# The last two downward products of a two-layer transformer on one core: ring banks, and a last tile-by-tile finish

### Which function is being tuned?

```python
# second layer; x is (8, 256, 256), MLP = 1024, 16 heads of 64
mod = silu(c) @ W_mod + b_mod
sh_msa, sc_msa, g_msa, sh_mlp, sc_mlp, g_mlp = split(mod, 6)
x = x + g_msa * attention(modulate(layernorm(x), sh_msa, sc_msa))   # ends in @ W_out + b_out
x = x + g_mlp * (gelu(modulate(layernorm(x), sh_mlp, sc_mlp) @ W1 + b1) @ W2 + b2)
```

### Which lines change?

The downward product of pass 14 goes into a ring bank, so it waits no longer for the gated projection of pass 15 to leave R. The four transposes that turn pass 15's normed tokens are issued within it, after 12 of its 16 products. The downward product of pass 15 takes one ring bank for each token tile, and the products of the first tile wait for Gelu's results two at a time. Each tile is gated, added to X by VectorE (not by GpSimd) and stored with a transfer of its own, 128 KB each. The other passes keep their order.

```diff
+LAST = PASSES - 1
@@ tensor: hidden
                 if n >= NB and i == 0:
                     bank, full = R, hid_full.sem
-                    pe.wait_ge(dng_ok.sem, dng_ok.at(n - 1, 1))
+                    if n < LAST:
+                        pe.wait_ge(dng_ok.sem, dng_ok.at(n - 1, 1))
+                    else:
+                        pe.wait_ge(pjg_ok.sem, pjg_ok.at(n, 1))
@@ tensor: down_second keeps passes 8 to 13
-                    pe.wait_ge(pjg_ok.sem, pjg_ok.at(min(n + 1, PASSES - 1), 1))
+                    pe.wait_ge(pjg_ok.sem, pjg_ok.at(n + 1, 1))
+            def down_beside(n, m):
+                pe.wait_ge(a_ok.sem, a_ok.at(n, 4))
+                bank, full = claim(pe, "dn", n)
+                for t in range(TT):
+                    for k in range(HID[1]):
+                        if (t, k) == (TT - 1, HID[1] // 2):
+                            turned("h2T", m, xn2, xn2_ok)
+                        ins = mm(bank[:, t * D:(t + 1) * D], hact[:, k, t * P:(t + 1) * P], w2[1][:, k, :], start=(k == 0), stop=(k == HID[1] - 1))
+                ins.then_inc(full, 1)
+
+            def down_last(n):
+                for t in range(TT):
+                    bank, full = claim(pe, "dn", n, t)
+                    for k in range(HID[1]):
+                        if t == 0 and k % 2 == 0:
+                            pe.wait_ge(a_ok.sem, a_ok.at(n, k // 2 + 1))
+                        ins = mm(bank[:, 0:D], hact[:, k, t * P:(t + 1) * P], w2[1][:, k, :], start=(k == 0), stop=(k == HID[1] - 1))
+                    ins.then_inc(full, 1)
@@ tensor: loop
                     if u in (3, 4):
                         for m in second(d):
-                            down_second(m, u - 3)
+                            if m < LAST - 1:
+                                down_second(m, u - 3)
+                            elif u == 3 and m < LAST:
+                                down_beside(m, b)
+                            elif u == 3:
+                                down_last(m)
...
                         for m in second(b):
-                            turned("h2T", m, xn2, xn2_ok)
+                            if m < LAST:
+                                turned("h2T", m, xn2, xn2_ok)
@@ sync: loop
                 for m in second(n - 2):
-                    sp.wait_ge(y_ok.sem, y_ok.at(m, 1))
-                    sp.dma_start(y_dst[m - NB], X[:, m - NB, :, :]).then_inc(stored, 16)
+                    if m < LAST:
+                        sp.wait_ge(y_ok.sem, y_ok.at(m, 1))
+                        sp.dma_start(y_dst[m - NB], X[:, m - NB, :, :]).then_inc(stored, 16)
+                    else:
+                        for t in range(TT):
+                            sp.wait_ge(yl_ok, t + 1)
+                            sp.dma_start(y_dst[m - NB][:, t, :], X[:, m - NB, t, :]).then_inc(stored, 16)
@@ gpsimd: loop
                         for m in second(d):
-                            add_down(m)
+                            if m < LAST:
+                                add_down(m)
@@ vector
+            def finish_last(n):
+                dve.wait_ge(y_ok.sem, y_ok.at(n, 0))
+                dve.wait_ge(g2_in.sem, g2_in.at(n, 16))
+                dve.wait_ge(x2b_ok.sem, x2b_ok.at(n, 1))
+                for t in range(TT):
+                    bank = filled(dve, "dn", n, t)
+                    v.tensor_tensor(dg[:, t, :], bank[:, 0:D], g2[:, 0, :], ALU.mult).then_inc(dl_ok, 1)
+                    dve.wait_ge(dl_ok, t + 1)
+                    v.tensor_tensor(X[:, n % NB, t, :], X[:, n % NB, t, :], dg[:, t, :], ALU.add).then_inc(yl_ok, 1)
+
             def gate_down(n):
-                if n < NB:
+                if n < NB or n == LAST - 1:
                     bank = filled(dve, "dn", n)
@@ vector: loop
                         for m in second(d):
-                            gate_down(m)
+                            if m < LAST:
+                                gate_down(m)
+                            else:
+                                finish_last(m)
```

More of the change, by code:

```diff
@@ L195, in build @@
         tanh_ok, sw_ok, a_ok = count("tanh_ok", 3, 0), count("sw_ok", 3, 0), count("a_ok", 3, 4)
+        dl_ok, yl_ok = sem("dl_ok"), sem("yl_ok")
         dng_ok, y_ok = count("dng_ok", 1), count("y_ok", 1)
@@ L653, in _ @@
                     sp.dma_start(g1[:, :, :], gates[m // NB][m % NB, 0:2 * D].partition_broadcast(P)).then_inc(g1_in.sem, 16)
-            sp.wait_ge(stored, 16 * NB)
+            sp.wait_ge(stored, 16 * (NB + 1))
         @block.gpsimd
```

### What did one profiled run look like?

One profiled execution on the slowest core, in us unless ns is written; L12 is line 12 of the kernel. 1 busy time (PEld: TensorE's weight loads), 2 busy tenths in 40 slices (PEclk: granted clock), 3 DMA queues, 4 the chain that ended last, 5 costly groups with the idle time before them and its releaser, 6 DMA issues.

```text
span 929.4 us, 16907 instructions
## 1 busy us (share of the span) xinstructions
PE 835.3 (90%) x6288; PEld 651.4 (70%) x6288; DVE 581.3 (63%) x1360; ACT 459.8 (49%) x1238; POOL 143.6 (15%) x153
## 2 busy tenths in 40 slices
PE   5746789999999887979989999999999999999997
PEld 1334557777677765757877788788787877887775
DVE  4775686867868564766664666566665675664710
ACT  2335456445463354445443745647457447465421
POOL 1221222223221120001000101011111010110111
PEclk9768799999999999889999999999999999999999
DMA  8240000000000000000011001001000010010000
GB/s 302 92 187 1 13 1 2 18 18 2 19 1 18 19 1 18 1 1 19 1 46 48 22 2 35 1 1 35 1 27 9 2 35 1 1 35 1 17 19 34
DMA packets 12543, 25.70 MB, mean 28 GB/s; under 512 B 2040, under 2 KB 7184, under 8 KB 11952
## 3 DMA queue, kind: packets, MB, share of 16 engines
q1 hardware_dynamic: 12464, 24.63, 7.7%
HBM read 22.46 MB, written 2.16 MB: 26 GB/s over the span
## 4 chain that ended last, share of the span: by engine, by line
PE 72%; DVE 16%; issue 5%; ACT 5%; SPq 1%; DMA 1%; POOL 0%; DVEq 0%; POOLq 0%; ACTq 0%
PE T L484 10%; PE T L341 9%; PE V L446 6%; PE T L364 6%; PE R L467 6%; PE T L353 6%; PE R L501 6%; PE T L383 5%; DVE nm L1082 4%; PE T L320 3%; PE T L492 2%; PE T L394 2%; PE R L432 2%; ACT pt L843 2%; PE R L484 2%
## 5 line engine op out<-in xcount | busy, mean ns | idle before, releaser
L853 ACT ACTIVATE pt<-T,negb 128x256 f32<-128x256 f32 x256 | 117.8, 475 | 57.2 <-DVE negb L1091 57.1
L484 PE MATMUL T<-h,ffn 128*128 128x256 f32 x576 | 134.3, 385 | 2.2 <-ACT pt L853 1.8
L1113 DVE TENSOR_TENSOR qk<-T,qk 128x512 fp32r<-128x512 f32 x64 | 44.3, 691 | 128.0 <-ACT qk L819 128.0
L484 PEld LDWEIGHTS T<-h,ffn 128*128 128x128 f32 x576 | 108.2, 192 | 18.4 <-issue 3.1
L341 PE MATMUL T<-hx,w_high 128*128 128x256 f32 x512 | 107.3, 293 | 4.1 <-issue 2.2
L1082 DVE TENSOR_REDUCE nm<-T 128x2 f32<-128x512 f32 x128 | 79.2, 680 | 46.0 <-PE T L394 45.8
L865 ACT COPY osb<-V 128x256 f32<-128x256 f32 x64 | 23.9, 373 | 160.8 <-PE V L446 160.4
L843 ACT ACTIVATE pt<-T 128x512 f32<-128x512 f32 x128 | 66.1, 603 | 66.8 <-PE T L417 66.8
L1100 DVE TENSOR_SCALAR pt<-pt,rinv 128x256 f32<-128x256 f32 x256 | 94.6, 432 | 2.2
L1088 DVE TENSOR_REDUCE negm<-T 128x2 f32<-128x512 f32 x128 | 82.0, 681 | 16.5 <-PE T L353 16.5
L341 PEld LDWEIGHTS T<-hx,w_high 128*128 128x128 f32 x512 | 83.7, 190 | 4.6 <-issue 4.4
(11 more groups left out here) (145 smaller groups left out, 1439.3 us busy)
## 6 DMA issues: line engine op xcount, KB each, us to landing
g<-gates SPq DMA_DIRECT2D x24, 256.0 KB, 3.4
w_raw<-in_W_qkv SPq DMA_DIRECT2D x1, 3072.0 KB, 10.0
X<-in_x SPq DMA_DIRECT2D x8, 256.0 KB, 10.3
ffn<-in_W SPq DMA_DIRECT2D x2, 1024.0 KB, 6.2
out<-X SPq DMA_DIRECT2D x8, 256.0 KB, 2.5
w_raw<-in_adaT SPq DMA_DIRECT2D x2, 768.0 KB, 5.5
w_raw<-in_W_mod SPq DMA_DIRECT2D x2, 768.0 KB, 8.4
wo<-in_W_out SPq DMA_DIRECT2D x1, 1024.0 KB, 12.1
```

Of the source, the lines that this page charges most:

```text
L484: ins = mm(bank[:, j * NTOK:(j + 1) * NTOK], ws[:, k, c:c + P], h2[:, k, :], start=(k == 0), stop=(k == FT - 1))
L853: ins = a.activation(weight(n, 2 * u + hh)[:, c], bank[:, c], ACT.Exp, bias=negb[:, u % 2, hh, t:t + 1], scale=SCALE[1], accum_out=rsum[:, ...
```

### What were the times without the change?

| | |
|---|---|
| time, median of 3 | 930.23 us (929.85 to 930.46) |
| the profiled execution's own time | 931.21 us |
| its span in the trace | 929.4 us |
| busy: PE, DVE, ACT, POOL | 835.3, 581.3, 459.8, 143.6 us |
| chain that ended last, by engine | PE 72%, DVE 16%, issue 5%, ACT 5% |
| granted clock of TensorE, mean of the span | 0.962 |
| granted clock, each stretch from 880 to 924.7 us | 1.00 |

### What did the forecast say?

From 892.6 us on, TensorE's order with its waits was taken to set the end. Savings of 2.0 us before the hidden layer, 1.0 at the last Gelu and 1.2 in the finish sum to 4.2 us: 926.0 us, range 925.3 to 927.0.

### What happened to the run time?

Change in run time: -0.52%.

The changed kernel takes 925.83 us (median of 7, 922.92 to 926.50) against 929.85 us of the kernel before (median of 7, 928.37 to 931.03). The ratio on record is 0.9948, 95% interval 0.9937 to 0.9960; it is not the quotient of these two medians, which is 0.9957 and lies within the interval. The profiled executions took 931.21 us before and 926.21 us after.

What follows compares the result with a forecast made beforehand.

Steps and rivals of the forecast that it cites:

- the sum of 4.2 us: Savings claimed on TensorE's path from 892.6 us to the end: 2.0, 1.0 and 1.2 us, giving 926.0 us.
- Ring bank and transposes within the product: Between pass 15's projection and hidden layer: product starts at once, transposes follow without a wait, ScalarE is covered; 2.0 us saved.
- The wait for the last Gelu: Between pass 15's hidden layer and last downward product: 1.03 us wait goes, six products being ready before it; 1.0 us saved.
- Gate, addition and store by tile: After the last product: 4.66 us become about 3.4 with smaller VectorE operations and a half-size store; 1.2 us saved.
- The fear that tokens normed too late would stall TensorE: At pass 15's transposes: VectorE's tokens come late and TensorE stalls; with two other effects, gain eaten, 930.5 us.
- The four waits within the last product: In pass 15's downward product: they break TensorE's prefetch of weights; with two other effects, gain eaten, 930.5 us.
- the two stores queue: At the end of the last pass: the stores queue behind each other; with two other effects, gain eaten, 930.5 us.

### Why was the prediction right in its mechanism, and wrong in the terms of its sum?

The prediction said 926.0 us, because TensorE would no longer wait in the last 30 us; the kernel took 925.83 us against 929.85 us, with a ratio on record of 0.9948. The main cause is shown: the waits on TensorE's path between the projection of the last pass and the last product are gone, and the finish behind it is shorter. From that projection's end to the end of the program, called the stretch below, the trace of the kernel before has 29.6 us, that of the changed kernel 24.3 us. Of these 5.3 us TensorE's path gives 3.64 (24.94 us before, 21.30 after) and the finish 1.66 (4.67 us before, 3.01 after).

The step that failed is the sum of 4.2 us. It priced each wait of TensorE at its length alone, and the halved store at almost nothing. The runs showed that each of three stalls had cost 0.23 to 0.24 us beyond its length, 0.7 us in all, and that the halved store gives 0.45 us; against that, the transposes took 0.11 us more than reckoned. So the sum was 1.1 us too small. That the time came so near to 926.0 us is in part luck: the medians moved by 4.0 us, 1.3 us less than the stretch. The first 160 us of the program, whose length differs by up to 3.3 us between the traces, can hold that, but the executions behind the medians were not traced.

- **Ring bank and transposes within the product: predicted 2.0 us, right in mechanism, too small.** With the product of pass 14 put back into R, and the transposes behind it, the stretch was 26.7 us, so this part is worth 2.4 us. With only the transposes moved behind the product it was 25.6 us: 1.3 us are the cover for transposes and ScalarE, 1.1 us the bank that need not be emptied first. The prediction gave TensorE's stream after a wait the same length as one without: 5.36 us for twelve products, cut from a row of 7.14 us for sixteen that followed a wait. They took 5.18 us, and the hidden layer behind them began without a refill too (1.73 us for its first eight records, 1.97 before).
- **The wait for the last Gelu: predicted 1.0 us, worth 1.3 to 1.4.** With all four results awaited before the first product the stretch was 25.7 us: 1.07 us of standing still and a product of 7.16 us in place of 6.92. The mis-sized term is the same refill of 0.24 us, not counted.
- **Gate, addition and store by tile: predicted 1.2 us, measured 1.66.** Gate and addition of the last tile end 0.90 us after the last product (two VectorE operations of 0.42 us), where before they took 2.12 us (0.69 on VectorE for 512 columns, 1.26 on GpSimd): 1.2 us, read from the two traces and not run alone, so the smaller tile and the change of engine are not told apart. The prediction left almost nothing for the halved store; with one store of 256 KB put back the end came 2.56 us after the last addition, with two of 128 KB 2.11 us, so it brings 0.45 us.
- **The fear that tokens normed too late would stall TensorE** came true in a small part. The prediction saw 0.4 us of room and no wait. The tokens were ready 0.15 us before the twelfth product ended, since the products ran faster than it reckoned; the loading of the transposes' weights, which begins 0.38 us before the product's end where nothing holds it up, waited 0.30 us for them, and the transposes took 0.56 us in place of 0.44 to 0.45. The four waits within the last product cost nothing that shows: it took 6.92 us, 32 records of 216 ns. Nor did the two stores queue: the first, issued at 918.97 us, landed after 1.7 us, and the second tile was ready to be stored at 922.29.

The refill is read from the records. A MATMUL record of 128x256 lasts 379 ns, but in a stream one ends every 216 ns (6.92 us / 32). After a wait the longest, taken to be the first, lasts 454 ns and hides behind nothing: 454 - 216 = 238 ns are lost once for every stall. The Trainium skill, "TensorE: Matmul & The Clock Gate", Part 2, says in its paragraph on the overlap of instructions that the drain of one matmul is covered by the fill of the next, which an isolated one cannot have. The traces agree in direction: 7.14 to 7.16 us after a wait, 6.91 to 6.92 us without one. The bank is not the reason, since a product in a ring bank took 7.16 us after a wait and eight records in R 1.73 us without one. Whether the drain is all of it is not shown: in the stream the weights of the last product begin to load 0.21 us ahead of it (914.09 and 914.30 us), after a wait 0.04 us ahead (917.54 and 917.58 us before the change).

The halved store saved much less than half of its time: 0.45 of 2.56 us. The Trainium skill, "DMA: Bandwidth & Descriptors", Latency and other measured facts, speaks of a DMA fixed cost of about 2 us. The two sizes here agree roughly: 2.11 us are left at half the bytes, and about 1.7 us would be left at none, an estimate that carries the step from 2.56 to 2.11 us on in a straight line.

### What carries over to other kernels?

At the end of a program, where one engine's order sets the time, give each product a bank that needs no emptying, put the small steps of the next stage inside the stream just behind the moment when their input is ready (leave room for the loading of their weights, which here began 0.38 us before the stream ahead of them ended), and split the last tile so that only its half is left to finish. Price a wait on TensorE as its length plus the refill behind it (here 0.24 us), and take the length of a stream from one that did not follow a wait. Where executions differ by more than a part is worth, compare a stretch between two events of the traces instead of the times.

### What did the runs show of the hardware?

That a stall of TensorE cost 0.24 us beyond its length was visible in the trace of the kernel before (1.97 us for eight records of the hidden layer in R after a wait, 5.18 for the next 24, which is 1.73 for eight) but not looked for. Unexpected was also how the traces scatter: from about 160 us on, all six agree within 0.6 us over 738 us, and what differs lies before, where the granted clock is 0.78 to 0.80 in the mean of the first 100 us. The clock goes with it: from 50 to 75 us it was 0.59 in the two traces that reached the first layer's downward products last (the kernels before and after the change, at 160.4 and 161.3 us), and 0.66 in the other four (158.0 to 160.0 us). It goes with the times within one kernel too: with all Gelu results awaited first, the three executions with a mean clock of 0.965 took 925.25 to 925.84 us, the three with 0.961 took 927.37 to 929.93 us. What sets that clock, and what else in those 160 us makes a difference, was not tried.
